# Score products of a cross-attention kernel issued as 64-token halves, eight tiles of the TensorE array instead of four

## The chip, the cores and the metric

The kernel runs on one core of a Trainium2 chip. The metric is the device time of one execution in microseconds (us). Engines are named as in the profile: PE is TensorE's matmul stream, PEld its weight loads, DVE is VectorE, ACT ScalarE, POOL GpSimd, SP SyncE, which only issues DMAs here.

## The reference

Hidden states of 8 x 512 tokens and 640 features attend to 77 context tokens of 1024 features for each of 8 batches, with 20 heads of 32. The drawn context has 77 tokens, so all of it goes to the text branch, and the other branches are empty.

```python
q = _heads(hidden_states @ to_q_w)                   # 20 heads of 32
h_txt = _sdpa(q, _heads(ehs_txt @ to_k_w), _heads(ehs_txt @ to_v_w))
#   s = einsum('bhqd,bhkd->bhqk', q, k) / sqrt(32);  p = softmax(s);  einsum('bhqk,bhkd->bhqd', p, v)
out = _merge(h_txt) @ to_out_w + to_out_b
out = out + hidden_states
```

## The kernel before

Work on the attention is cut into 40 units: 8 batches times 5 groups of four heads. Unit u is batch u // 5, group u % 5. A unit has 512 tokens (four tiles of 128, TT = 4) and four heads (GH = 4) of 32 features, which fill the 128 partitions.

First the keys (L571) and the values (L615) of all batches are projected, while weights arrive; the first queries follow. Large products are made of three passes over a split into a high and a low part, in a format in which one record in the trace is one matmul (L571, L615, L627). The score products (L662) and the products with the values (L685) are plain F32: each of these matmuls stands twice in the trace, as two loads and two matmul records (1280 records at L662 for 640 matmuls).

In the steady state TensorE's program per unit is a fixed order written out in the loop at L736: `attend(u)`, `scores(u+2)`, `queries(u+3)`, and, from u = 5 on, `output(u-5)`; in units 0 to 3 a block of `values` stands there instead. Queries and output are 15 matmuls each at L627.

- `scores(u)` (L644) takes, for each of four token tiles and four heads, the queries of 128 tokens (32 rows, 128 columns) as the stationary operand and the 77 keys of that head as the moving one. Head h lies in partitions 32h to 32h+31, and its scores go to PSUM bank h, to columns 77t to 77t+76. The last of the 16 matmuls raises `s_ready`. Every matmul starts and ends its own sum.
- `attend(u)` (L667) has 48 matmuls of 32 rows and 32 columns, with 128 moving columns: 16 tiles of the array, one after another, for each of three pieces i of the keys. Pieces 1 and 2 add to what piece 0 left in PSUM (banks 4 to 7). The last raises `pv_ready`.
- `queries(u)` (L631) writes bank 4 (QBANK = VBANK = 4), and so waits, from u = 3 on, for `pv_moved` of unit u-2. In the loop this is the copy of the values that `attend` has just made: ACT's L411, which starts when `attend` has ended, while `scores(u+2)` runs.
- DVE takes the scores: row maxima (L486) and differences (L488), for two banks at a time; ACT makes the exponentials (L397), DVE the sums (L494, L496), POOL the products with the inverse sums (L326), DVE the transposes (L505) that the next `attend` waits for (`tr_done`).
- The output of a unit (L627) goes to bank 0, once DVE has read the scores there (`sub_done`); DVE adds bias and residual (L524), and SP stores it.

Of the kernel before, what the change touches and what calls it, by code (L numbers as in the profile page):

```python
# [10 lines left out]
P = 128  # L11
B, S, C = 8, 512, 640
CA, KEYS = 1024, 77
HEADS, HD = 20, 32
GH = P // HD
# [17 lines left out]
SBANK, OBANK, LATE_V_BANK = 0, 0, 1  # L33
# [22 lines left out]
def cross_attention(nc, xT, ctxT, wq, wk, wv, wo, bias, outT, v_scratch):  # L56
# [10 lines left out]
    with stack:  # L67
        def sbuf(name, shape, dt):
            return stack.enter_context(nc.sbuf_tensor(name, shape, dt))
# [30 lines left out]
        keys_s = sbuf("keys", [P, G, CTX], F32)  # L100
        q_s = sbuf("queries", [P, 2, S], F32)
# [22 lines left out]
        psum = stack.enter_context(nc.psum_tensor("psum", [P, 8, BANK], F32))  # L124
# [443 lines left out]
        def _(pe):  # L568
# [75 lines left out]
            def scores(u):  # L644
                b, g = u // G, u % G
                pe.wait_ge(q_moved, u + 1)
                if u == 0:
                    pe.wait_ge(k_moved, 2 * G)
                    pe.wait_ge(v_moved, 2)
                else:  # L650
                    pe.wait_ge(sub_done, 2 * u)

                if u == UNITS - 1:
                    pe.wait_ge(out_done, LATE - 2)
                elif u - 8 >= 0:
                    pe.wait_ge(out_done, u - 7)
                elif u >= 2:
                    pe.wait_ge(v_moved, min(FIRST_V + u - 2, len(V_ORDER)))
                for t in range(TT):
                    for h in range(GH):  # L660
                        rows = slice(h * HD, (h + 1) * HD)
                        last = nc.tensor.matmul(psum[:, SBANK + h, t * KEYS:(t + 1) * KEYS],  # L662
                                                q_s[rows, u % 2, t * P:(t + 1) * P],
                                                keys_s[rows, g, b * KEYS:(b + 1) * KEYS], start=True, stop=True)
                last.then_inc(s_ready, 1)

            def attend(u):  # L667
# [59 lines left out]
            queries(0)  # L727
            values(2)
            scores(0)
            queries(1)  # L730
            values(3)
            scores(1)
            queries(2)
            values(4)
            values(5)
            for u in range(UNITS - 3):  # L736
                attend(u)
                scores(u + 2)
                queries(u + 3)
                for n in V_IN.get(u, ()):  # L740
                    values(n)
                if u - G >= 0:
                    output(u - G)
# [45 lines left out]
```

## Time and profile before

| | us |
|---|---|
| median of 3 runs | 463.7 (463.67 to 464.67) |
| the profiled execution | 464.32 |
| its span in the profile | 462.3 |
| PE busy | 455.1 (98%) |
| DVE busy | 317.1 (69%) |
| POOL busy | 198.7 (43%) |
| ACT busy | 180.3 (39%) |

The granted clock of TensorE is full in all 40 slices of the span. The profiled execution's own time is 2.0 us over its span, and 0.6 us over the median of the runs. A matmul's end is modelled, and matmuls overlap, so PE's busy time doesn't say that it is at its peak; a group's mean is the time of one record from its start to its modelled end, not the pace of the group.

### The profile page before, as it was taken

The numbers are of one execution on the slowest core, as the hardware profiler recorded it, in microseconds if no ns is written. First come the engines' busy times: TensorE is split into PE (matmuls) and PEld (weight loads), VectorE is DVE, ScalarE is ACT, GpSimd is POOL, SyncE is SP. The second block draws the span as 40 slices with busy tenths as digits, with TensorE's granted clock in tenths as the row PEclk, the third lists the DMA queues.
The fourth block names the chain that finished last, engine by engine and source line by source line (L and its number), as shares of the span: only waits on it lengthen the run. The fifth ranks groups of instructions, "written<-read, shape, count | busy, mean of one in ns | idle before, by whom it ended". The sixth has DMA issues, their size and how long they took to land.

```text
span 462.3 us, 15313 instructions
## 1 busy us (share of the span) xinstructions
PE 455.1 (98%) x6833; PEld 380.0 (82%) x6833; DVE 317.1 (69%) x486; ACT 180.3 (39%) x302; POOL 198.7 (43%) x165
## 2 busy tenths in 40 slices
PE   8999999989999999999999999999999999999997
PEld 8999898878768788878888788878888788887886
DVE  5862273766987777767777677767777677776623
ACT  6864132544733333434343343433344343322300
POOL 3000023665846554465545654455544654344310
PEclk9999999999999999999999999999999999999999
DMA  8994211222733234332433234323442333111513
GB/s 302 368 323 164 59 59 32 78 74 76 246 97 87 91 113 120 94 89 94 128 109 88 69 117 139 93 69 97 126 123 71 89 92 91 57 47 48 179 74 115
DMA packets 32524, 53.02 MB, mean 115 GB/s; under 512 B 5195, under 2 KB 12843, under 8 KB 32427
## 3 DMA queue, kind: packets, MB, share of 16 engines
q1 hardware_dynamic: 32458, 52.05, 35.8%
q8 instruction: 54, 0.88, 0.8%
q14 instruction: 12, 0.09, 0.1%
HBM read 39.96 MB, written 13.70 MB: 116 GB/s over the span
## 4 chain that ended last, share of the span: by engine, by line
PE 95%; DVE 2%; DMA 1%; POOL 1%; ACT 1%; issue 0%; SPq 0%
PE psum L627 59%; PE psum L685 12%; PE psum L662 9%; PE psum L615 8%; PE psum L571 7%; DMA work<-wk 1%; DVE work L488 1%; DVE smax L486 1%; DVE arena L473 1%; POOL arena L338 1%; DVE work L505 0%; ACT arena L375 0%; DVE ssum L494 0%; ACT arena L420 0%; ACT queries L401 0%
## 5 line engine op out<-in xcount | busy, mean ns | idle before, releaser
L627 PE MATMUL psum<-arena 128*128 128x512 f32 (+1 forms) x1215 | 285.5, 391 | 2.2 <-POOL arena L338 1.2
L627 PEld LDWEIGHTS psum<-arena 128*128 128x128 f32 x1215 | 222.7, 188 | 50.8 <-issue 1.9
L326 POOL TENSOR_TENSOR work<-work,ssum 128x616 f32<-128x616 f32 x80 | 97.8, 1227 | 141.1 <-DVE ssum L496 141.1
L505 DVE STREAM_TRANSPOSE work<-work 128x640 f32<-128x640 f32 x80 | 67.1, 840 | 42.3 <-PE psum L685 41.4
L397 ACT ACTIVATE work<-work 128x616 f32<-128x616 f32 x80 | 57.7, 721 | 91.5 <-DVE work L488 91.5
L486 DVE TENSOR_REDUCE smax<-psum 128x8 f32<-128x616 f32 x80 | 63.6, 795 | 22.4 <-PE psum L662 22.4
L332 POOL TENSOR_TENSOR arena<-attention,arena 128x512 fp32r<-128x512 f32 x39 | 50.5, 1295 | 53.5 <-ACT arena L413 53.5
L411 ACT ACTIVATE attention<-psum 128x512 f32<-128x512 f32 x39 | 23.3, 597 | 121.8 <-PE psum L685 121.8
L488 DVE TENSOR_TENSOR work<-psum,smax 128x616 f32<-128x616 f32 x80 | 64.0, 800 | 2.7
L685 PE MATMUL psum<-work,values 32*32 32x128 f32 x3840 | 59.4, 278 | 1.1 <-ACT queries L401 1.1
L494 DVE TENSOR_REDUCE ssum<-work 128x8 f32<-128x616 f32 x80 | 59.9, 749 | 0.0
L685 PEld LDWEIGHTS psum<-work,values 32*32 32x32 f32 x3840 | 44.8, 103 | 18.2 <-issue 13.9
L524 DVE SCALAR_TENSOR_TENSOR io<-psum,bias_sb,io 128x512 f32<-128x512 f32 x35 | 26.2, 750 | 41.4 <-PE psum L627 41.4
L338 POOL TENSOR_TENSOR arena<-xstage,arena 128x512 fp32r<-128x512 f32 x35 | 44.8, 1285 | 6.1 <-ACT arena L420 6.1
L662 PEld LDWEIGHTS psum<-keys,queries 32*128 32x128 f32 x1280 | 39.3, 186 | 8.0 <-issue 8.0
L662 PE MATMUL psum<-keys,queries 32*128 32x77 f32 x1280 | 45.2, 277 | 0.0
L473 DVE TENSOR_TENSOR arena<-work,arena 128x640 fp32r<-128x640 f32 (+4 forms) x42 | 26.1, 675 | 17.6 <-ACT arena L375 17.3
L615 PE MATMUL psum<-arena 128*128 128x384 f32 (+3 forms) x240 | 36.4, 309 | 0.0
L615 PEld LDWEIGHTS psum<-arena 128*128 128x128 f32 (+1 forms) x240 | 35.6, 184 | 0.7
L571 PE MATMUL psum<-arena 128*128 128x308 f32 x240 | 34.4, 305 | 0.2 <-ACT arena L375 0.2
L571 PEld LDWEIGHTS psum<-arena 128*128 128x128 f32 x240 | 34.0, 188 | 0.5 <-ACT arena L375 0.4
L375 ACT ACTIVATE arena<-work 128x640 fp32r<-128x640 f32 (+4 forms) x42 | 23.8, 614 | 6.0 <-DMA work<-ctxT 2.6
(23 smaller groups left out, 123.4 us busy)
## 6 DMA issues: line engine op xcount, KB each, us to landing
xstage<-xT SPq DMA_DIRECT2D x37, 256.0 KB, 4.3
io<-xT SPq DMA_DIRECT2D x35, 256.0 KB, 3.8
outT<-io SPq DMA_DIRECT2D x35, 256.0 KB, 2.8
values<-v_scratch SPq DMA_DIRECT2D x96, 40.0 KB
work<-wk SPq DMA_DIRECT2D x8, 320.0 KB, 4.5
work<-wv SPq DMA_DIRECT2D x8, 320.0 KB, 5.3
work<-ctxT SPq DMA_DIRECT2D x8, 308.0 KB, 4.4
work<-xT SPq DMA_DIRECT2D x8, 256.0 KB, 3.6
```

The costliest lines, as they stand in the source:

```text
L326: nc.gpsimd.tensor_tensor(p, p, rows8(ssum, i).unsqueeze(3).broadcast_to([P, TT, 2, KEYS]), ALU.mult).then_inc(norm_done, 1)
L332: nc.gpsimd.tensor_tensor(a[:, LO, u % G, :], a_whole[:, :], a[:, HI, u % G, :].bitcast(F32), ALU.subtract).then_inc(al_done, 1)
L397: nc.scalar.activation(p, p, ACT.Exp, scale=SCALE).then_inc(exp_done, 1)
L486: nc.vector.reduce_max(top, s, AXIS_X).then_inc(max_done, 1)
L488: nc.vector.tensor_tensor(p, s, top.unsqueeze(3).broadcast_to([P, TT, 2, KEYS]), ALU.subtract).then_inc(sub_done, 1)
L494: nc.vector.reduce_sum(rows, heads(half_prob(u, i)), AXIS_X).then_inc(sum_done, 1)
L505: nc.vector.transpose(pT[:, i, :, :].rearrange("p t n -> p (t n)"), half_prob(u, i)).then_inc(tr_done, 1)
L571: last = nc.tensor.matmul(psum[:, k_banks[group][m], 0:HALF], wk_s[:, a, k, m * P:(m + 1) * P], ctx_s[:, c, k, group * HALF:(group + 1) * ...
L615: last = nc.tensor.matmul(psum[0:count, bank, 0:PART[h][1]], ctx_s[:, a, k, at:at + count], wv_s[h][:, c, k, :], start=k == 0 and i == 0, ...
L627: last = nc.tensor.matmul(psum[:, bank, cols], w[:, a, k, m * P:(m + 1) * P], moving[:, c, k, cols], start=(k == 0 and i == 0), stop=(k == ...
L662: last = nc.tensor.matmul(psum[:, SBANK + h, t * KEYS:(t + 1) * KEYS], q_s[rows, u % 2, t * P:(t + 1) * P], keys_s[rows, g, b * KEYS:(b + ...
L685: done = nc.tensor.matmul(psum[h * HD:(h + 1) * HD, VBANK + q, 0:P], vq_s[rows, b % 2, e, i, m * HD:(m + 1) * HD], pT[rows, pair, :, 32 * ...
```

## The change

`scores` takes the queries of 64 tokens instead of 128 as the stationary operand. A matmul then uses 32 rows and 64 columns of the array, and its output goes to the first or the last 64 partitions of the bank. For each token tile there are two halves of four matmuls each, so a unit has 32 matmuls instead of 16, on eight tiles of the array instead of four. Each has the same 77 moving columns as before. Banks, columns, the waits ahead of the block and the one semaphore behind it stay as they are.

```diff
                 for t in range(TT):
-                    for h in range(GH):
-                        rows = slice(h * HD, (h + 1) * HD)
-                        last = nc.tensor.matmul(psum[:, SBANK + h, t * KEYS:(t + 1) * KEYS],
-                                                q_s[rows, u % 2, t * P:(t + 1) * P],
-                                                keys_s[rows, g, b * KEYS:(b + 1) * KEYS], start=True, stop=True)
+                    for half in range(2):
+                        tokens = slice(half * 64, half * 64 + 64)
+                        for h in range(GH):
+                            rows = slice(h * HD, (h + 1) * HD)
+                            last = nc.tensor.matmul(psum[tokens, SBANK + h, t * KEYS:(t + 1) * KEYS],
+                                                    q_s[rows, u % 2, t * P:(t + 1) * P][:, tokens],
+                                                    keys_s[rows, g, b * KEYS:(b + 1) * KEYS], start=True, stop=True)
                 last.then_inc(s_ready, 1)
```

On the other engines and the DMA queues nothing moves. TensorE's program around one score block of the steady state before (a number behind x counts matmuls; L685 is `attend`, L662 `scores`, the first L627 group `queries`, the second `output`; the names in brackets are the semaphores that a group's first matmul waits for):

```order
L685 MATMUL psum<-work,values 32x128 [waits tr_done,q_moved,pv_moved]
L685 MATMUL psum<-work,values 32x128 x47
L662 MATMUL psum<-keys,queries 128x77 [waits out_done,sub_done,q_moved]
L662 MATMUL psum<-keys,queries 128x77 x15
L627 MATMUL psum<-arena 128x512 [waits pv_moved,q_moved]
L627 MATMUL psum<-arena 128x512 x14
L627 MATMUL psum<-arena 128x512 [waits out_done,sub_done]
```

The same place on TensorE after the change:

```order
L687 MATMUL psum<-work,values 32x128 [waits tr_done,q_moved,pv_moved]
L687 MATMUL psum<-work,values 32x128 x47
L664 MATMUL psum<-keys,queries 64x77 [waits out_done,sub_done,q_moved]
L664 MATMUL psum<-keys,queries 64x77 x31
L627 MATMUL psum<-arena 128x512 [waits pv_moved,q_moved]
L627 MATMUL psum<-arena 128x512 x14
L627 MATMUL psum<-arena 128x512 [waits out_done,sub_done]
```

The score block has 32 matmuls of 64 columns for 16 of 128; no block changes its place, and the queries behind it still wait for `pv_moved`.

## Rows read from the trace of the kernel before

**Rows 1.** The page: PE's share, and the chain that ended last.
```profile
PE 455.1 (98%) x6833; PEld 380.0 (82%) x6833; DVE 317.1 (69%) x486; ACT 180.3 (39%) x302; POOL 198.7 (43%) x165
PE 95%; DVE 2%; DMA 1%; POOL 1%; ACT 1%; issue 0%; SPq 0%
```
**Rows 2.** The chain in order of time: start, us, engine and line; 240 to 275 us.
```profile
248.06 7.03 PE psum L627 x30
255.09 1.42 PE psum L685 x79
256.51 1.06 PE psum L662 x32
```
**Rows 3.** Timeline of one unit: start, us, engine, line, op, operands, [idle before <-releaser].
```profile
256.44 0.98 PEld L662 LDWEIGHTS psum<-keys,queries 32*128 32x128 f32 x32 [0.20 <-issue]
...
256.55 0.60 ACT L411 ACTIVATE attention<-psum 128x512 f32<-128x512 f32 x1 [3.48 <-PE psum L685]
...
257.50 0.53 PEld L627 LDWEIGHTS psum<-arena 128*128 128x128 f32 x3
```
**Rows 4.** Loads in the score block: those running at 256.50, and at 257.35 us.
```profile
256.44 0.20 PEld L662 LDWEIGHTS psum<-keys,queries 32*128 32x128 f32 x4 [0.20 <-issue]
...
257.21 0.21 PEld L662 LDWEIGHTS psum<-keys,queries 32*128 32x128 f32 x4
```
**Rows 5.** Groups by shape, weight loads: busy, mean ns of one | idle before.
```profile
L685 PEld LDWEIGHTS psum<-work,values 32*32 32x32 f32 x3840 | 44.8, 103 | 18.2 <-issue 13.9
L662 PEld LDWEIGHTS psum<-keys,queries 32*128 32x128 f32 x1280 | 39.3, 186 | 8.0 <-issue 8.0
...
L615 PEld LDWEIGHTS psum<-arena 128*104 128x104 f32 x48 | 6.9, 168 | 0.3
```
**Rows 6.** The value block's start: matmul records running at 255.14, at 255.30 us.
```profile
255.03 0.39 PE L685 MATMUL psum<-work,values 32*32 32x128 f32 x16
...
255.03 0.50 PE L685 MATMUL psum<-work,values 32*32 32x128 f32 x32
```
**Rows 7.** Loads of the value block running at 255.26, 255.38, 255.46, 255.54, 255.78, 255.86, 255.90 us.
```profile
255.16 0.10 PEld L685 LDWEIGHTS psum<-work,values 32*32 32x32 f32 x1
...
255.35 0.10 PEld L685 LDWEIGHTS psum<-work,values 32*32 32x32 f32 x1
...
255.46 0.10 PEld L685 LDWEIGHTS psum<-work,values 32*32 32x32 f32 x1
...
255.46 0.18 PEld L685 LDWEIGHTS psum<-work,values 32*32 32x32 f32 x9
...
255.69 0.16 PEld L685 LDWEIGHTS psum<-work,values 32*32 32x32 f32 x7
...
255.78 0.10 PEld L685 LDWEIGHTS psum<-work,values 32*32 32x32 f32 x1
...
255.89 0.10 PEld L685 LDWEIGHTS psum<-work,values 32*32 32x32 f32 x1
```
**Rows 8.** Timeline, another unit: the queries wait for ACT's copy.
```profile
86.43 0.98 PEld L662 LDWEIGHTS psum<-keys,queries 32*128 32x128 f32 x32 [0.20 <-issue]
...
86.96 0.59 ACT L411 ACTIVATE attention<-psum 128x512 f32<-128x512 f32 x1
...
87.66 0.53 PEld L627 LDWEIGHTS psum<-arena 128*128 128x128 f32 x3 [0.25 <-issue]
```
**Rows 9.** Timeline, another unit: the value block waits for ACT's copy of queries.
```profile
119.66 0.58 ACT L401 ACTIVATE queries<-psum 128x512 f32<-128x512 f32 x1
...
120.46 1.24 PEld L685 LDWEIGHTS psum<-work,values 32*32 32x32 f32 x96 [1.50 <-issue]
```
**Rows 10.** Timeline, 96 to 160 us: other waits of PE, and the score block after them.
```profile
97.83 3.68 PE L627 MATMUL psum<-arena 128*128 128x512 f32 x15 [1.18 <-POOL arena L338]
...
130.53 0.97 PE L627 MATMUL psum<-arena 128*128 128x512 f32 x3 [0.70 <-DVE arena L473]
...
132.84 0.98 PEld L662 LDWEIGHTS psum<-keys,queries 32*128 32x128 f32 x32 [0.20 <-issue]
```

## The prediction

> **What bounds the kernel now.** I read the page first: PE is busy for 455.1 us of the 462.3 us span, and 95% of the chain that ended last is PE [rows 1]. So the question is what one block of PE's program costs. The chain in order of time gives the steady unit: 7.03 us of queries and output, 1.42 of the value products, 1.06 of the scores, 9.51 us together [rows 2]. The score block thus has 1.06 us in each of 40 units, and what it gives up reaches the end only where PE finds its next work ready. The timeline of one unit shows both sides of it [rows 3]: the first score load at 256.44, the next product (queries) at 257.50.
>
> **What a round of scores costs now.** Every F32 matmul stands in the trace twice, with a load and a pass each. Four matmuls, one per head, run side by side. The first four loads start at 256.44 and the last four at 257.21 [rows 4]; the block has 32 loads, eight rounds of four, so seven rounds take 0.77 us, 0.110 us a round. What fills a round? The groups by shape give the load records: 103 ns at 32 columns, 168 at 104, 186 at 128 [rows 5]. The slope is (186 - 103) / 96 = 0.86 ns a column ((168 - 103) / 72 = 0.90), the rest a fixed part that overlaps. 128 columns take 128 x 0.86 = 0.110 us: the round is the load, and the pass runs beside it. A pass I read from the value block, where one stands by itself: a load there waits for the pass of its own tile to begin, and it starts at 255.35, the next one at 255.46 [rows 7]. That is 0.11 us for 128 moving columns, 0.86 ns each, or 0.066 us for 77. So a round now is 0.110 us of load over 0.066 us of pass.
>
> **The change, part by part.**
>
> *Shorter loads, eight tiles.* A load of 64 columns takes 64 x 0.86 = 0.055 us by the same slope, and the pass is as before, 0.066. If loads still run beside passes, a round is now the pass. A unit has 64 passes on eight tiles, so it is again eight rounds: 0.055 for the first load + 8 x 0.066 = 0.58 us for one tile. The eight tiles start one after another: the value block's first 16 records start in 0.11 us [rows 6], 0.007 us each, which puts the eighth tile 0.05 us behind; later in that block nine loads start within 0.08 us of 255.46, and as each matmul has two, that is some 0.017 us for a matmul and 0.12 us for seven. So the block ends 0.63 to 0.70 us after its first load. The old block by the same reckoning: 8 x 0.110 + 0.066 + 0.02 for the stagger of four = 0.97 us; the 0.09 us up to 1.06 is the change to full-array products, which stays. The block is 0.27 to 0.34 us shorter. I count 0.27, since the slower pace is the one seen in the middle of a block.
>
> *Twice as many instructions.* 640 more F32 matmuls, 1280 more loads and passes. They cost nothing beyond the above if PE starts them as fast as in the value block, where 32 passes have begun between 255.03 and 255.30 [rows 6], 0.008 us each; 64 passes need 0.5 us of starts, under the 0.63. The cover is thin, but it is there.
>
> The Trainium skill (TensorE: Matmul & The Clock Gate, "Wait — 56ns, not 53.3ns?") says that the starts of two matmuls never come closer than about 25 ns, however few columns they have. By it 64 passes would take at least 1.6 us where 1.06 stands now, and the kernel would be some 30 us slower. The trace disagrees for matmuls on different tiles of the array, by the 0.008 us above, so I give this rule no term.
>
> *What is late next.* The queries wait for `pv_moved`, ACT's copy of the values that `attend` has left, since both use bank 4. That copy doesn't depend on the scores: it starts at 256.55, when `attend` is done, and ends at 256.55 + 0.60 = 257.15 [rows 3]. Now that wait is hidden under the scores. How soon behind ACT's end does PE load? In the unit at 86 us the wait shows: ACT ends at 86.96 + 0.59 = 87.55, the load is at 87.66 [rows 8], 0.11 us later. In another place, with more waits behind each other, it is 120.46 - (119.66 + 0.58) = 0.22 us [rows 9]. I take 0.11, the same wait of the same instruction. The queries then start at 257.26 at the earliest, 0.24 us sooner than now. So the block's 0.27 is cut to 0.24 a unit (0.13 with the longer latency): a new wait of 0.03 us takes the rest. DVE gets its scores sooner and gains slack; the next `attend` waits for DVE's transposes and ACT's query copy, which move with the scores and the queries.
>
> *The sum.* Eight of the 40 score blocks lie ahead of 130.53 us, where PE waits for other engines anyhow: 1.18 us for POOL at 97.83, 1.10 for ACT's query copy at 120.49 (the wait of rows 9), 0.70 for DVE at 130.53 [rows 9, 10]. What is won ahead of these may be waited away, or may move ACT and POOL too: 0 to 8 x 0.24 = 1.9 us, I take half, 1.0. From the block at 132.84 on there are 32: 31 with queries behind them, 31 x 0.24 = 7.4, and the last, which has an output behind it, 0.3. Together 8.7 us. The profiled execution takes 464.32, span and the 2.0 us around it; 464.3 - 8.7 = 455.6, and on the median of 463.7 this is **455.0 us**. The bounds of this case: 31 x 0.13 + 0.3 = 4.3 (459.4) if the copy's wait is the long one, and 1.9 + 7.4 + 0.3 = 9.6 (454.1).
>
> **The rivals.**
>
> *One hole in the block (459.8 us).* The value block doesn't go on as it begins. Its seventeenth matmul, the first on a tile already used, has its first load at 255.16, but the second only at 255.35, and the eighteenth starts at 255.46 [rows 7]. Such a hole comes again later in the block: a load at 255.78, the next at 255.89, with 0.017 us between matmuls elsewhere. Nothing in the rows tells whether it comes from the number of matmuls in flight (16 is all that the old score block has) or from the reuse of a tile. If it is the number, the new block has one hole, behind its sixteenth matmul, and goes as the first 32 matmuls of the value block do: its eighteenth loads at 255.46 and its 32nd 14 x 0.017 later, at 255.69, where a load does start [rows 7], 0.67 us after the first, then 0.055 + 2 x 0.066, in all 0.86 us against 0.97. That is 0.11 us a unit, 33 to 40 of them, 3.6 to 4.4 us: 459.3 to 460.1.
>
> *Each reuse of a tile waits (slower, 469.7 us).* If the hole belongs to the reuse of a tile that is cut by columns, the new block has three, one at each new token tile. For: the value block's holes start at matmuls that come back to a tile. Against: the old scores reuse each of four row tiles three times, and their seven rounds are even, 0.110 us [rows 4]; the value matmuls add to the same PSUM words, the scores don't. Price of one hole: the load at 255.16 starts when the tile's earlier second pass has begun, so that pass of 0.11 ends about 255.27, and the next begins at 255.35: 0.08 us at least. If all behind it waits too, the eighteenth matmul is at 255.46 where it could have been near 255.26: 0.20 us. With three holes the block is 0.70 + 0.24 to 0.70 + 0.60, against 0.97; it decides for slower above 0.09 us a hole. At the middle, 0.14, it is 1.12, 0.15 us longer, 40 times: 6.0 us, 469.7. At 0.08 it is 1.2 us faster, about no change; at 0.20 13 us slower, which I think too much, since other tiles' passes fill such holes.
>
> *Loads no longer run beside passes on half the columns (467.4 us).* A round is then 0.055 + 0.066 = 0.121, the block 8 x 0.121 + 0.12 = 1.09 against 0.97, 40 x 0.12 = 4.8, less what the early waits take up, some 1 us: 467.5. Against it: in the value block a load at 255.16 starts while its tile is at work, and this is on 32 columns.
>
> **How the numbers follow.** No hole: 0.50. One hole: 0.16. A hole at each reuse: 0.25, of which 0.04 near no change. Loads in line: 0.05. Anything else: 0.04, of which 0.03 leaves the time as it is and 0.01, starts that are slower than counted, makes it longer. Within 0.3% (1.4 us), about what a measurement of this kernel can tell from no change, lies 0.07; faster 0.66; slower 0.27. The range starts below the best sum at 453.5 and goes through the one hole to 468.5, which takes in the serial loads and the lower part of the reuse case, and leaves out its upper part; the likeliest case alone is 454 to 459.4.
>
> **What would show it.** If it goes as forecast, the score block's first load to the next product is about 0.82 us, the last loads start some 0.55 us after the first, records start at an even pace, and a new wait of the queries' first load for ACT's copy at L411 stands in most units, with the 0.11 us latency. A hole shows as a stretch of the block in which no score load starts, once at the seventeenth matmul or at the ninth, seventeenth and twenty-fifth. Serial loads show as rounds of 0.12 us. The forecast is wrong if the block is longer than 1.06 us, or if the units from 133 us on are shorter by more than 0.3 us or by less than 0.15.

## The result and the profile after

The changed kernel takes 460.96 us in the median of five runs (460.27 to 463.65) against 463.78 before: a ratio of 0.9932, 95% interval 0.9906 to 0.9957. It is faster, by 2.8 us where 8.7 were forecast. The profiled execution took 460.41 us, its span 458.4, 3.9 less than before. Two executions in later runs, of 2331 us (changed kernel) and 1492 us (kernel before), count as slow, as do two of the kernel with 128 instructions more (469 us); no ratio below holds them.

The chain in order of time, 240 to 275 us (start, us, engine and line), the answer to [rows 2]; L664 is the score block:

```profile
247.65 7.04 PE psum L627 x30
254.69 1.42 PE psum L687 x79
256.10 0.88 PE psum L664 x54
```

Queries and output and the value block are as before, the scores take 0.88 us instead of 1.06. 0.18 us in 40 units would be 7.2 us. The timeline of one unit has the first score load and the next product, as [rows 3] did:

```profile
246.70 0.79 PEld L664 LDWEIGHTS psum<-keys,queries 32*64 32x64 f32 x64 [0.20 <-issue]
...
246.81 0.60 ACT L411 ACTIVATE attention<-psum 128x512 f32<-128x512 f32 x1 [3.51 <-PE psum L687]
...
247.58 0.53 PEld L627 LDWEIGHTS psum<-arena 128*128 128x128 f32 x3
```

ACT's copy ends at 246.81 + 0.60 = 247.41, and with 0.11 us behind it the queries could have begun at 247.52. They begin at 247.58: the scores are still the later of the two. The group of the score loads, for [rows 5], has a mean of 130 ns; from 186 that is 56 ns for 64 columns, 0.88 ns a column.

```profile
L664 PEld LDWEIGHTS psum<-keys,queries 32*64 32x64 f32 x2560 | 32.1, 130 | 9.8 <-issue 9.8
```

What is the block doing in its 0.79 us of loads? These are the loads that run at 246.94, 247.05, 247.10 and 247.30 us, one line for each moment (start of the first of them, time to the end of the last, how many); one load is 0.13 us long:

```profile
246.82 0.24 PEld L664 LDWEIGHTS psum<-keys,queries 32*64 32x64 f32 x16
...
246.92 0.23 PEld L664 LDWEIGHTS psum<-keys,queries 32*64 32x64 f32 x5
...
247.02 0.20 PEld L664 LDWEIGHTS psum<-keys,queries 32*64 32x64 f32 x3
...
247.17 0.25 PEld L664 LDWEIGHTS psum<-keys,queries 32*64 32x64 f32 x16
```

Sixteen loads run at once, then five, then three, then sixteen again. The hole lies behind the sixteenth matmul: single records give 0.254 us after the block's first load for the seventeenth's first load and 0.375 for the eighteenth's. Up to there two rounds of eight went at 0.066 us a pass, each tile taken up again at once; from there a matmul starts each 0.017 us.

And there is a second loss, which no row of before hinted at. Weight loads of two stretches, the third score block and the ninth:

```profile
77.83 0.76 PEld L664 LDWEIGHTS psum<-keys,queries 32*64 32x64 f32 x61 [0.20 <-issue]
...
79.56 0.19 PEld L664 LDWEIGHTS psum<-keys,queries 32*64 32x64 f32 x3 [0.97 <-issue]
...
133.79 0.61 PEld L664 LDWEIGHTS psum<-keys,queries 32*64 32x64 f32 x42 [0.20 <-issue]
...
135.16 0.33 PEld L664 LDWEIGHTS psum<-keys,queries 32*64 32x64 f32 x22 [0.76 <-issue]
```

PE stands still in the middle of a block, for 0.97 and 0.76 us, and waits for no semaphore that the profile shows ("issue"). No wait stands there in the code: the 32 matmuls follow each other.

The account of the 3.9 us of span: 36 of the 40 score blocks take 0.88 us, 36 x 0.18 = 6.5 won. The third takes 2.01 and the ninth 1.79 against 1.06, 1.7 lost. The fourth and fifth win nothing, since the queries behind them wait for ACT's copy and for POOL as before. The first score block began 0.67 us later, at 54.82 against 54.15; a second trace of the kernel before has it at 54.89, so that is chance in the loading. 6.5 - 1.7 - 0.7 = 4.1, and the missing 0.2 is what the eighth block won: the ninth starts no earlier for it, since PE waits longer for DVE ahead of it (1.1 us in all against 0.7). The account holds to some tenths only: that second trace, late as it begins, ends at a span of 462.4, since its units take 9.49 us and not 9.51.

### The profile page after: what moved, and what is told of

It is laid out like the page before. It is cut to its first block, busy times and chain, and to the rows that moved or that the text cites. A ratio compares the mean times of both kernels' runs of the same rounds, so it can differ in the third digit from the quotient of the medians.

```text
span 458.4 us, 17873 instructions
## 1 busy us (share of the span) xinstructions
PE 449.3 (98%) x8113; PEld 373.6 (82%) x8113; DVE 316.1 (69%) x486; ACT 180.4 (39%) x302; POOL 198.7 (43%) x165
## 4 chain that ended last, share of the span: by engine, by line
PE 93%; DVE 3%; ACT 1%; DMA 1%; issue 1%; POOL 1%; SPq 0%; DVEq 0%
PE psum L627 59%; PE psum L687 12%; PE psum L615 8%; PE psum L571 8%; PE psum L664 7%; DMA work<-wk 1%; DVE work L488 1%; DVE smax L486 1%; DVE arena L473 1%; POOL arena L338 1%; DVE work L505 1%; ACT arena L420 0%; ACT arena L375 0%; DVE ssum L494 0%; ACT queries L401 0%
## 5 line engine op out<-in xcount | busy, mean ns | idle before, releaser
L627 PE MATMUL psum<-arena 128*128 128x512 f32 (+1 forms) x1215 | 285.6, 391 | 2.7 <-POOL arena L338 1.4
L627 PEld LDWEIGHTS psum<-arena 128*128 128x128 f32 x1215 | 222.7, 188 | 51.8 <-issue 2.3
L664 PE MATMUL psum<-keys,queries 32*64 32x77 f32 x2560 | 38.7, 238 | 1.4 <-issue 1.4
L664 PEld LDWEIGHTS psum<-keys,queries 32*64 32x64 f32 x2560 | 32.1, 130 | 9.8 <-issue 9.8
```

The lines of the kernel that those rows point to most:

```text
L627: last = nc.tensor.matmul(psum[:, bank, cols], w[:, a, k, m * P:(m + 1) * P], moving[:, c, k, cols], start=(k == 0 and i == 0), stop=(k == ...
L664: last = nc.tensor.matmul(psum[tokens, SBANK + h, t * KEYS:(t + 1) * KEYS], q_s[rows, u % 2, t * P:(t + 1) * P][:, tokens], keys_s[rows, g ...
```

## The experiments

The ratios below are to runs of the kernel before on the same chip. Places of gaps are counted in PE's recorded instructions (loads, matmuls, PE's own waits and one drain) from the program's start.

**1. The changed kernel again, and the kernel before again.** No edit.

> The changed kernel once more, to see what repeats. In the first trace of it the score block takes 0.88 us from its first load to the next product, against 1.06 before, in nearly all units, but two score blocks (the third, and the one at 134 us) stood still inside for 0.8 to 1.0 us with nothing that they waited for. Theory A, the supply of PE's program: the two gaps lie 2305 recorded PE instructions apart, nine times 256 and one, and would come at the same place of the program again; the time is 460 to 461 us. Theory B, chance (the memory system is busy): the gaps come elsewhere or not at all, and the time lies between 459 and 461.

> The kernel before once more. Its start (the first queries at 46.36 us) and its waits between 97 and 131 us tell how much of the 0.67 us that the changed kernel was late at its first score block is chance: 0.3 us or more of difference between two traces of one kernel would make it so. No gap inside a score or value block is expected by theory A, since 16 matmuls fewer a unit leave the supply more time.

461.2 us, ratio 0.9916 (0.9891 to 0.9941). The loads around the gaps:

```profile
79.96 0.19 PEld L664 LDWEIGHTS psum<-keys,queries 32*64 32x64 f32 x3 [1.61 <-issue]
...
134.18 0.61 PEld L664 LDWEIGHTS psum<-keys,queries 32*64 32x64 f32 x42 [0.20 <-issue]
135.20 0.33 PEld L664 LDWEIGHTS psum<-keys,queries 32*64 32x64 f32 x22 [0.41 <-issue]
```

The same places to the instruction, three loads and 22 loads ahead of the blocks' ends, with other lengths (1.61 and 0.41 us). The kernel before (464.2) had no such gap, and its first score block at 54.89. So the place belongs to the program, and the length changes from run to run. A third run of the changed kernel, beside experiment 5, says the same:

> The changed kernel beside these on the same chip: theory A gaps in the third and the ninth score block at the same instructions as before, of 0.3 to 1.7 us each, 460 to 461 us; theory B gaps elsewhere.

460.8 us, 0.9922 (0.9900 to 0.9944); gaps again ahead of the last three loads of the third block and the last 22 of the ninth, 1.66 and 0.77 us. A third one, of 0.28 us, came in the fifth block, ahead of its last 20 loads.

The page's row on the DMA queue that brings instructions tells the size of a piece. Queue, kind: packets, MB, share; the changed kernel:

```profile
q8 instruction: 64, 1.05, 1.0%
```

Before it was 54 packets. Ten packets more go with 2560 more PE instructions: 256 a packet. The two gaps stand behind 1473 and 3777 recorded instructions, 2304 apart; both leave 193 when divided by 256.

The trace has the time of each packet, too. In the changed kernel one fills the stretch from 77.31 to 78.24 us and one that from 132.81 to 133.70; each stretch shows the line below, and there is no other such packet from there to the ends of the gaps at 79.56 and 135.16 us:

```profile
q8 instruction: 1, 0.02, 6.2%
```

The gaps end 1.32 and 1.46 us after these landings. The traces below say the same. All fourteen of this case have one packet for each full 256 of PE's recorded instructions. Without a wait in the code, PE stands still for 0.28 us or more in 22 places, always behind 193 + 256 n instructions for some whole n, and goes on 1.16 to 1.58 us after the nth packet has landed. None of the 872 such places, with a gap or without, is passed sooner than 1.16 us after that. So what PE lacks in a gap is the next 256 instructions of its program, a piece from here on. Why the place is 193 and not 256, no run shows.

**2. Shift the program by 64 and by 128 instructions.** 16 or 32 small matmuls behind the warm-up:

```diff
             for i in range(WAKE):
                 nc.tensor.matmul(psum[:, 7, 0:P], warm, warm, start=True, stop=True)
+            for i in range(16):    # pad128: 32
+                nc.tensor.matmul(psum[0:32, 7, 0:32], warm[0:32, 0:32], warm[0:32, 0:32], start=True, stop=True)
```

> 16 small F32 matmuls of 32 rows, 32 columns and 32 moving columns more behind the warm-up matmuls, 64 PE instructions; they lie in the time in which PE waits for the first keys, or put that off by up to 1 us. Theory A: every piece of 256 instructions then ends 64 instructions earlier in the program: the gap of the third score block moves from its 61st load to about its 29th, that of the ninth from its 42nd to about its 10th, or the gaps vanish where the piece is there in time. Theory B: no relation to the old places. Time by A 459 to 461, by B the same as the changed kernel.

> 32 small matmuls instead of 16, 128 PE instructions. Theory A: the ends of the pieces move out of the third and the ninth score block into the value blocks ahead of them, which have 192 instructions in 1.4 us and not 128 in 0.9, so the gaps should come in those value blocks or vanish; if they vanish the time is 1.5 us less than that of the changed kernel, some 459.5 us, less what the padding puts off at the start (up to 1 us). Theory B: no relation, the time of the changed kernel.

With 64: 459.85 us, 0.9892 (0.9865 to 0.9918), though the keys begin 1.6 us later than in the changed kernel (6.97 against 5.35) and the records grant the full clock only from 9.98 us on. No score block has a gap; one is left, in the queries at 109 us:

```profile
110.09 1.00 PEld L627 LDWEIGHTS psum<-arena 128*128 128x128 f32 x5 [0.56 <-issue]
```

It stands at remainder 193. With 128: 463.69 us, 0.9969 (0.9939 to 0.9999), and gaps in the fourth, the eighth and the last score block, all at remainder 193. Not all of its time is the gaps': its keys begin at 8.68 us, with the full clock from 13.75 us on, and its trace is of the longest of twelve executions (469.22 us; the shortest took 461.78). The gaps did not move into value blocks as expected, but the remainder held in every case. The reason shows in the spacing: a unit has 192 + 128 + 60 matmul records and loads and a few waits, 384, which is 1.5 pieces, so a shift of 128 brings every second unit to where the others were. The value and the score block together are 320 instructions in 2.3 us; where a piece ends at the start of them, the next ends in the score block some 1.8 us later, and the piece behind it may not be there yet.

**3. The same shift without the delay, first try.**

```diff
-WAKE = 9
+WAKE, WAKE_SMALL = 5, 20
```

> The changed kernel with 64 PE instructions more ahead of the keys, but in about the same time: 5 warm-up matmuls of 128 columns and 20 small ones for the 9. Theory A (all gaps inside score blocks so far stood at the same place within a piece of 256 PE instructions; with 64 instructions of shift no score block holds it soon after a value block holds another): no gap inside a score block, and the time is that of the kernel with 16 small matmuls added (459.9) less the 1.8 us that these put off the start: 458.0, between 457.3 and 458.9. Theory B (chance): gaps in score blocks again, 460 to 461.

460.93 us, 0.9919 (0.9890 to 0.9949): missed by 2.9 us. No score block had a gap, but the key products were slow at first: 17 of them lie between 6 and 10 us, where the changed kernel has 31 between 6.9 and 10.9. Its clock records begin at 10.98 us, at the full clock, against 4.68 us in the kernel before. Up to there a key product starts each 0.257 us, from there on each 0.141: the weaker warm-up had left TensorE on the lower of its two clock levels (1.2 instead of 2.4 GHz). The gap in the queries at 109 us was longer, too, 1.11 us against 0.56.

**4. What makes the hole, and what a tile costs.** Three kernels: the score operands in bfloat16, so that a matmul is one load and one pass; the halves as the outer loop; and 32 tokens on 32 columns.

```diff
-        keys_s = sbuf("keys", [P, G, CTX], F32)
-        q_s = sbuf("queries", [P, 2, S], F32)
+        keys_s = sbuf("keys", [P, G, CTX], BF16)
+        q_s = sbuf("queries", [P, 2, S], BF16)
```

> The changed kernel with queries and keys of the score products kept in bfloat16: each matmul is one load and one pass, not two (its scores have the precision of bfloat16). What makes the hole behind the sixteenth matmul? Theory H1, the number of instructions in flight (64 = 16 F32 matmuls of four): now 32 matmuls are 64 instructions, no hole, the 32 loads start within 0.25 to 0.35 us. Theory H2, the number of matmuls (16): a hole of 0.1 us or more behind the sixteenth. By either the block is so short (0.45 us) that the queries wait for ACT's copy of the values: first score load to next product 0.82 us in most units, 0.06 us less than now (0.88), and not 0.45.

A single execution, 454.04 us. The loads running 0.10 us into a block, and one unit:

```profile
250.90 0.19 PEld L665 LDWEIGHTS psum<-keys,queries 32*64 32x64 bf16 x24 [0.20 <-issue]
...
250.90 0.23 PEld L665 LDWEIGHTS psum<-keys,queries 32*64 32x64 bf16 x32 [0.20 <-issue]
...
251.01 0.60 ACT L412 ACTIVATE attention<-psum 128x512 f32<-128x512 f32 x1 [3.54 <-PE psum L688]
...
251.72 3.29 PEld L628 LDWEIGHTS psum<-arena 128*128 128x128 f32 x15 [0.59 <-issue]
```

All 32 loads are through in 0.23 us, with no hole behind the sixteenth matmul. So the number of matmuls, 16, does not make the hole. A limit of 64 instructions in flight, 16 F32 matmuls of four or 32 of these of two, fits both kernels; since bfloat16 also shortens loads and passes, this run alone does not show that the limit is the cause. The queries then begin at 251.72, 0.82 us after the first score load and 0.11 behind the end of ACT's copy at 251.61: the wait that the prediction put behind the scores is real, and it ends just 0.06 us ahead of the changed kernel's scores. The waits of PE in this kernel have it as their largest:

```profile
PE psum L628 <- ACT attention L412: 16.3, 32, 0.9
```

The halves as the outer loop:

```diff
-                for t in range(TT):
-                    for half in range(2):
-                        tokens = slice(half * 64, half * 64 + 64)
+                for half in range(2):
+                    tokens = slice(half * 64, half * 64 + 64)
+                    for t in range(TT):
```

> The changed kernel with the halves as the outer loop: all four token tiles of the first half, then those of the second. Loads are short as in the changed kernel, but only four tiles are at work at a time, each comes back every four matmuls. Theory: a round is the pass, 0.066 us, and there are 16 of them: 0.055 + 16 x 0.066 + 0.02 + 0.09 = 1.22 us from the first load to the next product; the hole behind the sixteenth matmul falls under that or adds up to 0.1. 1.22 to 1.32 against 1.06 before and 0.88 now: 470 to 474 us, slower than before. Rival: the shorter loads alone carry the gain, then it is near the changed kernel's 461.

467.77 us, 1.0061 (1.0037 to 1.0084): slower than before, less than expected, with gaps at the same two instructions as in the changed kernel (1.10 and 0.62 us). The chain:

```profile
250.09 1.08 PE psum L664 x60
```

1.08 us a block, not 1.22. Single records show why: four tiles at a time take 0.067 us a round, as reckoned, but the second half's first matmul, the seventeenth, starts 0.34 us into the block, while the first half's tiles still have passes queued; the halves overlap. So the pass is 0.066 us on a column-cut tile that comes back every round, with no wait at the reuse, and the gain needs eight tiles at work.

Quarters:

```diff
-                    for half in range(2):
-                        tokens = slice(half * 64, half * 64 + 64)
+                    for part in range(4):
+                        tokens = slice(part * 32, part * 32 + 32)
```

> 32 tokens and 32 columns to a matmul: 64 matmuls a unit on 16 tiles. Theory H (the block is bound by how fast PE gets its instructions: 16 matmuls at once, then a hole, then 0.017 us a matmul): like the value block, which has 48 such matmuls in 1.2 us of starts, 64 take about 1.6 us, the block 1.75 us; some 0.7 us a unit more than before, 490 us and more with gaps at piece ends. Rival (only the array counts): 0.03 + 8 x 0.066 + 0.11 + 0.09 = 0.76 us a block, faster than the changed kernel.

A single execution, 487.21 us. The loads of one unit's value and score block, and of the product behind them:

```profile
249.88 1.22 PEld L687 LDWEIGHTS psum<-work,values 32*32 32x32 f32 x96 [0.35 <-issue]
...
251.04 1.57 PEld L664 LDWEIGHTS psum<-keys,queries 32*32 32x32 f32 x128
...
252.72 0.30 PEld L627 LDWEIGHTS psum<-arena 128*128 128x128 f32 x2
```

The score block takes 1.68 us here, 1.59 in most units. Shorter loads on more tiles make it 0.7 us longer than halves do: the block has no fast start, and from 0.15 us on a matmul starts each 0.020 us (0.017 with short pauses). That fits a block bound by how fast PE gets its instructions, though the hole of 0.12 that was expected of it does not appear in most blocks; the rival, that only the array counts (0.76 us a block), fell. One thing is won back that was not expected: the scores begin 1.16 us behind the value block's first load, not 1.42 as with halves, probably because both blocks now cut the array in the same way; no other run bears on that. PE also stood still in five score blocks (7.4 us in all), at remainder 193.

**5. The shift, with the warm-up kept whole.** Small matmuls ahead of the nine, each on its own tile, so that they run side by side:

```diff
+            for i in range(12):    # lead64: 16, lead176: 44
+                r, c = slice(i % 4 * 32, i % 4 * 32 + 32), slice(i // 4 % 4 * 32, i // 4 % 4 * 32 + 32)
+                nc.tensor.matmul(psum[c, i % 4, 0:32], warm[r, 0:32], warm[r, 0:32], start=True, stop=True)
             for i in range(WAKE):
```

> 12 small matmuls ahead of the warm-up, 48 PE instructions. Theory A: only one pair of piece ends lies closer than 2.3 us, 1.78 us apart in the third score and value block at about 80 us; all others are 3.4 us or more apart. A gap there, or none; no other gap. 458.5, between 457.8 and 459.8. Theory B: 460 to 461, gaps anywhere.

> The changed kernel with 16 small F32 matmuls, each on a tile of the array of its own, ahead of the nine warm-up matmuls: 64 PE instructions more, some 0.3 us, and the warm-up that brings the full clock stays whole (with 5 of 9 warm-up matmuls the full clock came at 10.98 us, not 4.3 to 4.7, and some 20 key matmuls ran at 0.257 us instead of 0.142). Theory A: no gap inside a score block; by the spacing of piece ends in the trace with 64 instructions of shift one pair of ends lies only 1.9 us apart, in the queries at 109 us, where 0.7 to 1.3 us were lost, so that gap stays. 458.8, between 458.0 and 459.8. Theory B (chance): 460 to 461.

> 44 small matmuls ahead of the warm-up, 176 PE instructions, 0.6 us or so at the start. Theory A: one pair of piece ends is 1.97 us apart, at 118 us, just ahead of PE's wait of 1.4 us for ACT's query copy, which can hide a gap; the next closest is 2.4 us. No gap that costs: 458.3, between 457.5 and 459.6. Theory B: 460 to 461.

With 48 instructions: **458.23 us, 0.9866 (0.9847 to 0.9884)**, 458.14 to 458.82 over its runs. The third and the ninth score block, loads and next product:

```profile
77.60 0.79 PEld L664 LDWEIGHTS psum<-keys,queries 32*64 32x64 f32 x64 [0.20 <-issue]
78.48 0.53 PEld L627 LDWEIGHTS psum<-arena 128*128 128x128 f32 x3
...
132.41 0.79 PEld L664 LDWEIGHTS psum<-keys,queries 32*64 32x64 f32 x64 [0.20 <-issue]
133.29 0.76 PEld L627 LDWEIGHTS psum<-arena 128*128 128x128 f32 x4
```

0.88 us each, no gap anywhere. With 64: 458.76, 0.9875 (0.9856 to 0.9893); the gap expected in the queries is there (0.37 us at 107 us). With 176: 462.42, 0.9955 (0.9938 to 0.9973), a miss: a gap of 1.78 us came in the queries at 116 us, and one in the score block at 124 us, both at remainder 193:

```profile
118.25 0.87 PEld L627 LDWEIGHTS psum<-arena 128*128 128x128 f32 x4 [1.78 <-issue]
...
126.01 0.61 PEld L664 LDWEIGHTS psum<-keys,queries 32*64 32x64 f32 x44 [2.05 <-issue]
```

So the spacing of piece ends tells where a gap can come, but not how long it gets; it ends with the landing of the packet. The place rule held in all ten traces that have such gaps: the remainder is 193 wherever the shift puts it. The profile names no releaser for them; the landings of experiment 1 do.

## Why the prediction was wrong

- **The bound, right.** PE's program sets the pace, and 0.18 us less in a score block is 0.18 us less in a unit. The units from 142 us on went from 9.51 to 9.33 us; less than the 0.24 forecast, above the 0.15 named as the point below which it fails.
- **The round of scores, right.** Load-bound before, at 0.86 ns a column; the 64-column load is 56 ns shorter. The pass of 0.066 us, and that it sets the round once loads are short, held: two rounds of eight, and all rounds in the four-tile kernel.
- **"Twice as many instructions cost nothing beyond the above": this step failed.** It counted starts of 0.008 us each, from the first sixteen matmuls of a value block, and a kernel with 32 matmuls leaves that stretch. The block loses 0.12 us behind the sixteenth matmul and then starts one in 0.017 us: 0.88 us where 0.82 were forecast with the wait for ACT. Of the 4.8 us between the 8.7 forecast and the 3.9 of the span, the 0.06 in 32 units are 1.9, and the gaps, which come of the same instructions, 1.7; most of the rest is the early units' 1.0. What came is the rival of one hole (0.16), not the likeliest case. That rival's gain was undersized: it took the value block's schedule as it stands, whose passes are longer (0.11 us, not 0.066) and whose hole ends 0.44 us into the block, not 0.375, and came to 0.11 us a unit instead of 0.18. That the median lies only 1.2 us from its 459.8 is luck: the gaps, which it didn't have, about made up for that. The Trainium skill (TensorE: Matmul & The Clock Gate, "Architectural detail: the array is 16× 32×32, not 1× 128×128") gives TensorE a queue of 64. The hole behind 16 F32 matmuls of four instructions, and its absence with 32 of two, agree with that number, though the bfloat16 kernel also has shorter loads and passes.
- **The reuse of a tile costs nothing.** The rival at 0.25 fell: in the changed kernel the ninth matmul is the first on a used tile and follows without a wait.
- **Loads beside passes** held on half the columns: a tile's third load starts 0.121 us into the block, its second pass at 0.119.
- **What is late next** held but did not decide: the score block ends 0.06 us behind the point at which ACT's copy would let the queries go. The bfloat16 kernel met the wait at 0.82 us as worked out.
- **The early units.** Half of their gain was allowed (1.0 us). Blocks one, two, six, seven and eight got shorter by 0.18 us each, of which the eighth's was waited away; the fourth and fifth gave nothing, and the late start took 0.67.
- **The gaps at the ends of program pieces** were in no term and no rival; they cost 1.7 us in the first profile, and 2.6 us in the median of the runs beside the shifted kernel (460.8 against 458.2).

Sized by what was measured, 36 x 0.18 = 6.5 us less 1.7 for the gaps stand against 8.7. Without the gaps the kernel is 6.1 us faster than before (458.23 against 464.37 on the same chip).

## What to carry to other kernels

A matmul cut into smaller tiles shortens loads and uses more of the array, but it multiplies PE's instructions: count them per block. Here the first 64 of a block that starts after a pause went at once, and the rest at a slower pace (a matmul each 0.017 us for 0.007). Read the pace from the middle of a long block, not from its start. Where PE stands still inside a block without a wait, count its instructions: here gaps came at one remainder of 256, and 12 idle matmuls at the start of the program were worth 2.6 us.

## What the runs showed of the hardware that was not expected

PE's program came in packets of 256 instructions, and blocks that use 320 instructions in 2.3 us ran dry in a few units, for 0.3 to 2.5 us, until 1.16 to 1.58 us after a packet had landed. After some of the gaps the granted clock fell. Windows of the kernel with 176 instructions more (us, busy time of PE, PEld, DVE, ACT, POOL with counts, PEclk, DMA share, GB/s), behind its gap that ended at 126.01 us:

```profile
125.00:127.00 2.00, 0.98 (x47) 0.90 (x48) 0.15 (x1) 1.90 (x4) 2.00 (x3) 1.00 0.94 306
127.60:130.90 3.30, 3.30 (x9) 2.58 (x8) 3.23 (x6) 1.44 (x2) 0.55 (x1) 0.50 0.12 33
131.00:133.00 2.00, 2.00 (x10) 1.65 (x9) 1.97 (x4) 0.92 (x2) 0.49 (x1) 1.00 0.00 0
```

PE had been idle for 2.05 us ahead of 126.01 and for 1.78 ahead of 118.25; the clock stood at half, the 1.2 GHz level, from 127.55 us on for 3.4 us: nine full-size products in 3.30 us, where the next 2.00 us have ten. It also fell after gaps of 2.46 and 1.32 us in the kernel with 128 instructions more, but not after one of 1.61 us in the second run of the changed kernel, nor after the longest of the quarters, 2.47 us, so the length of the gap alone does not decide it.
